# Slot banks by parity, row maxima split on GpSimd and a reordered quantised stage in a transformer kernel on one core

## The diff under test

Five things are changed.

1. In A, C and D slot u of a batch takes bank (u + n) % 3, n being the batch's parity, and before(n, u) gives the slot whose consumer has to be done: 13, 14 or 15 of the batch before for slots 0 to 2, and slot 0 never waits for slot 15.
2. Items move. In C PR- stands ahead of x7 (VectorE: ahead of s14). In D T1- stands ahead of x3, p5 behind x5, p1 behind x6, p2 behind x7; VectorE does T1- right after s7; ScalarE follows.
3. neg_max moves from VectorE to GpSimd, with two holds each time; NM0 and NM1 stay in VectorE's strings but do nothing. The row maxima s0 and s8 wait until the split of the batch before has read its maxima.
4. In D the masks are only the 128x128 block on the diagonal, for both heads of a slot, so that every mask product has 256 columns; the rest of the bank is overwritten by the first product of the scores.
5. In B VectorE makes centred and centred_max inside the loop over y2, then middle in turn with front, then the first codes (quantise) in turn with middle, then scale1, y_update, the second codes and y_stats.

```
-    "C": "... x6 v0 NM0 x7 PR- T0",
+    "C": "... x6 v0 NM0 PR- x7 T0",
-    "C": "... p5 N s12 s13 s14 s15 NM1 PR- T0",
+    "C": "... p5 N s12 s13 PR- s14 s15 NM1 T0",
-MHA_PE = "x0 NM1- T0- x1 v1- x2 p3 x3 T1- p0 x4 p4 p5 x5 OT- p1 x6 NM0 p2 x7 v0 PR-"
+MHA_PE = "x0 NM1- T0- x1 v1- x2 p3 T1- x3 p0 x4 p4 x5 p5 OT- x6 p1 NM0 x7 p2 v0 PR-"
-MHA_DVE = "... R1 s6 s7 NM0 s8 s9 T1- N s10 s11 PX- s12 s13 s14 s15 NM1 PR-"
+MHA_DVE = "... R1 s6 s7 T1- NM0 s8 s9 N s10 s11 PX- s12 s13 s14 s15 NM1 PR-"
...
+            def bank(n, u):
+                return (u + n) % 3
+
+            def before(n, u):
+                if u > 2:
+                    return u - 2
+                return max(p for p in range(16) if bank(1 - n, p) == bank(n, u)) - 15
...
+                def neg_max(s, m):
+                    i = s[0]
+                    pool.wait_ge(sc_used, 16 * (i + 1) + 8 * m + 8)
...
+                    hold(10 + m)
...
+                    g.tensor_copy(rows[:, :, :, 0], whole).then_inc(nm_step, 1)
+                    pool.wait_ge(nm_step, done + 1)
+                    g.tensor_tensor(rest, whole, rows[:, :, :, 0], ALU.subtract).then_inc(nm_step, 1)
+                    pool.wait_ge(nm_step, done + 2)
+                    hold(10 + m)
+                    g.tensor_copy(rows[:, :, :, 1], rest).then_inc(nm_step, 1)
+                    pool.wait_ge(nm_step, done + 3)
+                    g.tensor_tensor(rows[:, :, :, 2], rest, rows[:, :, :, 1], ALU.subtract).then_inc(nm_step, 1)
...
                     if there(i, "s0"):
                         queries(at(s, 1))
                         ones(at(s, 1))
+                        neg_max(s, 0)
                     if there(i, "p0"):
                         split(at(s, 2))
                         keys(at(s, 2))
                         if not gathered:
                             bias(at(s, 2))
+                    if there(i, "NM1"):
+                        neg_max(s, 1)
...
+                    if u % 8 == 0 and known(b, 1):
+                        dve.wait_ge(nm_step, 8 * (b - 1) + 4 * m + 4)
...
-                    mm(out, self.IDB[:], MASKQ[:, t, None, 0:keys].broadcast_to((P, 2, keys)), start=True, ...)
+                    mm(out[:, :, keys - P:keys], self.IDB[:], MASKQ[:, None].broadcast_to((P, 2, P)), start=True, ...)
```

More of the change, by code:

```diff
@@ L454, in bias @@
                     g.tensor_tensor(xs, xs, FB[:, None, 0:D].broadcast_to((P, 2, D)), ALU.add).then_inc(x_biased, 1)
+                def neg_max(s, m):
+                    i = s[0]
+                    pool.wait_ge(sc_used, 16 * (i + 1) + 8 * m + 8)
+                    if known(i, 0):
+                        if m == 0:
+                            filled(pool, at(s, -1), "NM0")
+                        else:
+                            filled(pool, s, "NM1-")
+                    hold(10 + m)
+                    rows = NMS[:, m].rearrange("p u (r c) -> p u r c", r=4)
+                    whole = NM[:].rearrange("p e t r m -> p (e t) r m")[:, :, :, m]
+                    rest = NMR[:].rearrange("p e t r m -> p (e t) r m")[:, :, :, m]
+                    done = 8 * (i + 1) + 4 * m
+                    g.tensor_copy(rows[:, :, :, 0], whole).then_inc(nm_step, 1)
[6 more added lines that the diff above has]
+                    g.tensor_tensor(rows[:, :, :, 2], rest, rows[:, :, :, 1], ALU.subtract).then_inc(nm_step, 1)
                 def prologue():
@@ L686, in item @@
                         post(s)
-                    elif x in ("NM0", "NM1"):
-                        neg_max(s, int(x[2]))
                 def prologue():
@@ L698, in prologue @@
                         item(f"s{u}", started(-1))
-                    item("NM0", started(-1))
-                    item("NM1", started(-1))
                 def step(s):
@@ L785, in scores @@
                         pe.wait_ge(ke_ready, 4 * (b + 1))
-                    done = 16 * b + (u - 2 if u > 2 else (0, -2, -1)[u])
+                    done = 16 * b + before(n, u)
                     if known(b, 1) or u > 2:
@@ L1130, in ones, with neg_max @@
                     g.tensor_copy(VP[:, n, :, :, 0:DK], VS[:]).then_inc(vp_ready, 1)
+                def neg_max(s, m):
+                    i = s[0]
+                    pool.wait_ge(sc_used, 16 * (i + 1) + 8 * m + 8)
+                    if known(i, 0):
+                        if m == 0:
+                            filled(pool, at(s, -1), "NM0")
+                        else:
+                            filled(pool, s, "NM1-")
+                    hold(12 + m)
+                    rows = NMS[:, m].rearrange("p u (r c) -> p u r c", r=4)
+                    whole = NM[:].rearrange("p e t r m -> p (e t) r m")[:, :, :, m]
+                    rest = NMR[:].rearrange("p e t r m -> p (e t) r m")[:, :, :, m]
+                    done = 8 * (i + 1) + 4 * m
+                    g.tensor_copy(rows[:, :, :, 0], whole).then_inc(nm_step, 1)
+                    pool.wait_ge(nm_step, done + 1)
+                    g.tensor_tensor(rest, whole, rows[:, :, :, 0], ALU.subtract).then_inc(nm_step, 1)
+                    pool.wait_ge(nm_step, done + 2)
+                    hold(12 + m)
+                    g.tensor_copy(rows[:, :, :, 1], rest).then_inc(nm_step, 1)
+                    pool.wait_ge(nm_step, done + 3)
+                    g.tensor_tensor(rows[:, :, :, 2], rest, rows[:, :, :, 1], ALU.subtract).then_inc(nm_step, 1)
                 def prologue():
@@ L1921, in step @@
                         y_update(p - 1, 1 - n, 3)
+                    for k in range(K):
+                        if mid:
+                            second(p, k)
                     if mid:
```

133 lines of the change are left out of this document (52 added, 81 removed).

## The program it belongs to

```
# A: cross attention, one key and value head for 16 query heads
qp = (q @ Wq + bq).reshape(b, s, HEADS, DK).transpose(0, 2, 1, 3)
kp = k @ Wk + bk ; vp = v @ Wv + bv
attn = softmax(einsum('bhqd,bkd->bhqk', qp, kp), axis=-1)
x = x + tanh(g) * (einsum('bhqk,bkd->bhqd', attn, vp) @ Wo + bo)

# B: two quantised linear layers around a squared relu
h = act_scale * square(relu(bitlinear(x, norm1_w, w1))) + act_bias
y = bitlinear(h, norm2_w, w2)
# bitlinear: rmsnorm, then codes round(x * 127 / max|x|), then codes @ {-1, 0, 1}

# C: idx = argmax(qp @ kv) picks a memory row for each query, then attention as in A

# D: q and k are normed per head, scores are masked
scores = einsum('bhqd,bhkd->bhqk', q, k) * HD ** (-0.5)
scores = where(tril(ones((T, T))), scores, -inf)
x = x + softmax(scores) @ v @ wo.T, then the experts (E)
```

## Where the time went without the edit

| | us |
|---|---|
| median of three runs | 4516.61 |
| lowest and highest run | 4506.92, 4517.59 |
| the profiled execution | 4504.19 |
| its span in the trace | 4502.3 |
| TensorE busy in the span | 3970.4 (88%) |
| VectorE busy | 2662.7 (59%) |
| ScalarE busy | 2006.3 (45%) |
| GpSimd busy | 993.3 (22%) |

### Profiler output for the unedited kernel

How to read it: one execution, slowest core, us unless ns; L and a number is a source line. 1 busy time by engine, 2 the same in 40 slices (tenths; PEclk the granted TensorE clock), 3 DMA queues, 4 the chain that set the end, 5 groups by cost and what they waited for, 6 DMA issues and landing times. The chain is left out here.

```text
span 4502.3 us, 85912 instructions
## 1 busy us (share of the span) xinstructions
PE 3970.4 (88%) x29034; PEld 2739.8 (61%) x29034; DVE 2662.7 (59%) x6134; ACT 2006.3 (45%) x3548; POOL 993.3 (22%) x1840
## 2 busy tenths in 40 slices
PE   5999999645558999999979999999899999999999
PEld 3555555334445555555535555555588888888888
DVE  5766666578765777777746666666643333333333
ACT  2555555376653555555535445545432222223222
POOL 2443434000002333333224344444210000000000
PEclk8999999877777999999979999999999999999999
DMA  3000000000000000000000000000120000000000
GB/s 94 12 12 9 12 10 9 25 1 0 0 11 10 10 9 9 9 12 9 3 9 15 19 19 19 19 19 14 45 71 15 29 14 28 14 28 14 24 18 15
DMA packets 79354, 80.32 MB, mean 18 GB/s; under 512 B 4880, under 2 KB 76560, under 8 KB 79248
## 3 DMA queue, kind: packets, MB, share of 16 engines
q1 hardware_dynamic: 79248, 78.91, 5.6%
HBM read 53.73 MB, written 25.17 MB: 18 GB/s over the span
## 5 line engine op out<-in xcount | busy, mean ns | idle before, releaser
L621 DVE TENSOR_REDUCE a_neg_max<-psum 128x2 f32<-128x512 f32 x512 | 328.9, 685 | 192.6 <-PE psum L791 191.3
L1293 DVE TENSOR_REDUCE d_neg_max<-psum 128x2 f32<-128x256 f32 (+1 forms) x512 | 261.3, 553 | 280.6 <-PE psum L1456 278.6
L621 DVE TENSOR_REDUCE c_neg_max<-psum 128x2 f32<-128x512 f32 x512 | 328.6, 684 | 130.4 <-PE psum L791 129.7
L521 ACT ACTIVATE c_exps<-psum 128x512 f32<-128x512 f32 x512 | 277.9, 594 | 243.7 <-PE psum L813 243.6
L521 ACT ACTIVATE a_exps<-psum 128x512 f32<-128x512 f32 x512 | 278.0, 594 | 205.6 <-PE psum L813 205.2
L1196 ACT ACTIVATE d_exps<-psum 128x512 f32<-128x512 f32 (+1 forms) x512 | 223.3, 488 | 285.7 <-PE psum L1483 285.7
L2408 PE MATMUL psum<-e_hidden_l,e_e_l_high 128*128 128x512 f32 x1024 | 321.0, 395 | 0.8 <-POOL e_e_l_low L2170 0.8
L810 PE MATMUL psum<-a_q_by_parity,a_k_stationary 32*128 32x512 f32 x1536 | 270.9, 432 | 23.2 <-ACT a_exps L521 22.5
L791 PE MATMUL psum<-c_k_by_parity,c_q_high_low 32*128 32x512 f32 x1536 | 286.6, 440 | 5.2 <-DVE c_neg_max L621 5.2
L791 PE MATMUL psum<-a_k_by_parity,a_q_high_low 32*128 32x512 f32 x1536 | 267.9, 437 | 9.7 <-DVE a_neg_max L621 9.5
L810 PE MATMUL psum<-c_q_by_parity,c_k_stationary 32*128 32x512 f32 x1536 | 262.7, 436 | 3.8 <-ACT c_exps L521 3.0
(11 more groups left out here) (386 smaller groups left out, 9934.9 us busy)
## 6 DMA issues: line engine op xcount, KB each, us to landing
x_all<-in_x_dram SPq DMA_DIRECT2D x4, 2048.0 KB, 16.0
a_ctx<-in_ctx_t_dram SPq DMA_DIRECT2D x32, 256.0 KB, 2.7
c_ctx<-in_ctx_t_dram SPq DMA_DIRECT2D x32, 256.0 KB, 2.7
x_rows<-d_x SPq DMA_DIRECT2D x32, 256.0 KB, 2.2
out_dram<-d_y SPq DMA_DIRECT2D x32, 256.0 KB, 2.3
e_x<-x_rows SPq DMA_DIRECT2D x16, 512.0 KB, 4.3
e_y<-out_dram SPq DMA_DIRECT2D x16, 512.0 KB, 4.1
out_dram<-e_y SPq DMA_DIRECT2D x16, 512.0 KB, 3.2
```

Of the source, the lines that this page charges most:

```text
L521: s_.activation(EX[:, t], st_bank[t % 3], ACT.Exp).then_inc(exp_done, 1)
L621: v.tensor_reduce(NM[:, :, t, r, m], sc_bank[u % 3].rearrange("p (e k) -> p e k", e=2), AX.X, ALU.max, negate=True).then_inc(sc_used, 1)
L1293: v.tensor_reduce(NM[:, :, t, r, m], sc_bank[u % 3][:, 0:512 if t else 256].rearrange("p (e k) -> p e k", e=2), AX.X, ALU.max, negate=True ...
```

## Measured

New time over old: 0.9573, so faster.

The changed kernel takes 4319.43 us (median; 4311.43 to 4323.68) against 4511.76 for the kernel before: a ratio of 0.9573, 95% interval 0.9556 to 0.959. The prediction named 4305, and 4250 to 4400. Its profiled execution has a span of 4321.8 us, 180.5 less than that of before.

The account below looks back on a forecast made before the run. TensorE's work plus gaps was taken to bound A, C and D, a ring of waits on VectorE B. A -14, B -50, C -27, D -114 sum to -205 from 4504.19, 4299, plus 6: 4305 us; range 4250 to 4400.

Parts of the forecast that it names:

- A: Attention stage A: v1- follows NM1- directly, 0.44 us earlier at each of 31 seams, -14 us.
- C: Attention stage C: moved PR- saves 0.43 us, the gap at p5 0.41, about 0.87 a step, -27 us.
- D: Attention stage D: gap at p4 -41, masks -54, clock falls -19, together -114 us, a step about 25.3.
- B: Quantised stage B: wait at y_update goes, loop falls from 27.33 to 23.5 us, -50 us.
- GpSimd's chain: Split of the maxima, end of s15 to NM1-: six operations of 0.212 us plus hand-overs, 1.73 us, 0.13 less.
- p5 gap: Stage C: TensorE's 0.41 us gap at p5 goes, because VectorE reaches T1- about 1.5 us sooner.
- the gap: Stage D, TensorE's wait at p4 for VectorE's T1-: 1.53 us a step goes but about 0.1, -41 us.
- link waits: Stage B's loop: waits filled by interleaving VectorE's operations, 0.4 us a step.
- The slower rival: Six GpSimd operations stretched to 1.08 us each, chain 6.9 us: A, C, D lose, +184 us, about 4694; chance 0.05.
- the long-chain rival: GpSimd's six operations take 392 ns each, chain 2.81 us at the seams: +67 us, 4372; chance 0.13.
- The rival on the clock: Granted clock falls more often at the seams of A and C: +40 us, 4345; chance 0.10.
- The other rivals: Masks not on D's path, only -60 there, 4359, chance 0.08; ScalarE bounds B at 25 us, 4327, chance 0.06.

Follow-up runs that it names:

- the order of D alone: The kernel before with only stage D's new item order, split still on VectorE and masks still wide: 4461.90 us.
- the longer chain: The changed kernel with one more GpSimd operation, an unread memset of 128x1024, in each split of the maxima: 4485.00 us.

## Looking back

### Why the prediction was right, and where it was not

**GpSimd's chain: right.** 1.73 worked out, 1.74 measured. The six operations took 0.19 to 0.27 us each, not 0.212 all, and their hand-overs less. The Trainium skill, "GPSIMD Engine Reference", section 4.1 (Engine selection), calls GpSimd about twice as slow for two inputs. The trace does not agree at this size: GpSimd's subtractions take 0.23 and 0.27 us here, VectorE's 0.22 to 0.23 in the mean where they are shortest (the longest group, in C before, has 1.08).

**A: right, -12.9 for -14.** v1- follows NM1- directly. The step's median fell by 0.45 us, from 23.95 to 23.50, where 0.44 was worked out. What the prediction did not see is that the update of x on VectorE stood ahead of s14 and s15 and was part of the 3.06 us from x7 to the last maximum; with the update behind s15 that maximum came 0.77 us sooner, and A fell by another 29.

**C: mis-forecast, -5.8 for -27.** The step that failed is "x7 to NM1- is as in A ... with PR- ahead 6.62, which is 0.43 less". The 4.79 us from x7 to NM1- came out exactly. The term put at nothing was PR-'s bank: beside v0 PR- takes the bank that v0 has just filled and waits 0.48 us for ScalarE (0.56 in the median). That makes 7.56 us from NM0 to NM1- where the forecast's terms give 6.95, and 0.18 more than before instead of 0.43 less. The p5 gap did go, as forecast. Some 8 us of the shortfall lie behind the loop: from 2160 to 2180 C's last products ran at a granted clock of 0.53, in the profile of before not.

That explains the number, but not the 46 us by which C's old order is better (874.7). What was not asked is what the seam would be without the move. PR- ahead of x7 puts the update of x ahead of s14 and s15 on VectorE, so the last maximum comes later, and TensorE has 1.9 us less to do while the split runs. With the split on VectorE the move made NM0 to NM1- 0.9 us longer in the median (7.45 to 8.36), with the split on GpSimd 1.6 (6.08 to 7.64). So it did not pay on either engine, and it hid much of what the split's move gives in C. The rows of the prediction also leave out a third wait in C's step, at p0's transposes, for the same update of x:

```profile
1729.57 0.65 PE L727 MATMUL psum<-ident_f,c_xn 128*128 128x128 f32 x4 [0.67 <-DVE x_all L666]
```

It goes once the split is off VectorE, with the old order too.

**D: right in mechanism, -100 for -114.** A step is 25.6 us, not 25.3. The masks gave what was worked out: from the order of D alone to the changed kernel, two kernels in which TensorE waits nowhere in D's window, the step falls from 27.26 to 25.58, by 1.68 of 1.71. Alone they gave less, because VectorE's wait at p4 took some of it back. The term that was too large is the gap: without it the step came to 27.26 us, not 27.00. Why TensorE is busy 0.26 us longer in the new order isn't settled. With the falls the gap gave 52, not 60. And one term was not in the sum: the split's move to GpSimd is worth 10 us in D by itself, since on VectorE the split puts off s8, for which TensorE waits once the masks are narrow.

**B: right in mechanism, -61 for -50.** The term that was too small is the link waits. In the two steps of the earlier trace rows and of the result VectorE is busy for 21.80 and 21.54 us, and idle for 5.5 and 1.0. Of the 4.5 us that went, 3.4 are the wait at y_update and 1.1 the waits behind small operations, where 0.4 was put; the work itself took 0.3 less.

**The banks: nothing in the steps of A and D, as forecast; C is open.**

**The slower rival: its price was wrong.** It was put at 62*5.2 us for a chain of 6.9 and a break-even at 5. One more microsecond (0.95) cost 162 us from the start to the first expert product, so the gain of 180 would have been eaten by a chain of about 2.8 us (1.74 + 0.95*180/162, an estimate), which is the length of the long-chain rival (2.81). That rival was priced at +67 us, so its price was too low as well. Both prices leave out the clock. The rival on the clock, given 0.10, did not happen in the changed kernel (A's window is at 0.98 and was at 0.97, C's at 1.00 both times), and did with the longer chain. The Trainium skill, "TensorE: Matmul & The Clock Gate", section "HAM oscillation", describes a clock that falls again at every wait between groups of products. The trace of C with the longer chain agrees (0.89 or less in every step from the eighth on); in D before, with 1.53 us of waiting in each step, only 12 of 31 steps had a fall.

**The other rivals** did not happen: the masks were on the path, as the step of D shows, and ScalarE worked 18.9 us of B's 22.6.

### What to carry to other kernels

Before an item is moved on one engine, ask what comes with it on the others: PR- costs TensorE about 1.9 us on either side of x7, but ahead of x7 it put VectorE's update of x ahead of the last maxima, and C's seam grew wherever the split ran. In a seam that waits for a chain on other engines, put TensorE's free work behind the producer of that chain's input and nothing else of the consumer engine ahead of it. Do not add up parts that were each costed against the trace of before: in D masks and order gave 51 and 52 us alone, 90 together, and 100 with the split moved. And a gap that grows can cost more than its length: in C 28 us of waiting went with 76 us more, while the clock fell.
